# Expert-choice transposes at the end of a turn with their matmuls in the next turn; output sum on VectorE and gather semaphores per choice

**Profiler page.** How to read it: one execution, slowest core, us unless ns; L and a number is a source line. 1 busy time by engine, 2 the same in 40 slices (tenths; PEclk the granted TensorE clock), 3 DMA queues, 4 the chain that set the end, 5 groups by cost and what they waited for, 6 DMA issues and landing times. The chain is left out here.

```text
span 1803.1 us, 40346 instructions
## 1 busy us (share of the span) xinstructions
PE 1478.6 (82%) x12368; PEld 954.0 (53%) x12385; DVE 1128.1 (63%) x2870; ACT 714.0 (40%) x1429; POOL 547.4 (30%) x669
## 2 busy tenths in 40 slices
PE   2788988898888888888889827999999999676674
PEld 1244444444444444444444416788788888554553
DVE  4577666666766776766665435666665555467775
ACT  1355444454445444445445213344334444222222
POOL 4222223233223322332322114444420000255553
PEclk9899887987898888879979557999999999877777
DMA  2200100010001000100000024333321111223221
GB/s 79 75 24 7 36 31 27 15 35 29 23 17 35 29 8 33 35 29 6 29 19 13 12 72 134 106 99 104 99 76 47 47 47 41 61 78 93 85 80 49
DMA packets 64493, 88.42 MB, mean 49 GB/s; under 512 B 7587, under 2 KB 52019, under 8 KB 64438
## 3 DMA queue, kind: packets, MB, share of 16 engines
q1 hardware_dynamic: 42566, 44.95, 8.1%
q0 software_dynamic: 10176, 31.47, 5.9%
q10 hardware_dynamic: 11696, 11.27, 1.8%
HBM read 56.70 MB, written 30.97 MB: 49 GB/s over the span
## 5 line engine op out<-in xcount | busy, mean ns | idle before, releaser
L443 ACT ACTIVATE prob<-s 128x512 f32<-128x512 f32 (+1 forms) x512 | 273.7, 543 | 363.7 <-PE s L864 198.2
L569 DVE TENSOR_REDUCE negm_x<-s 128x2 f32<-128x512 f32 x256 | 171.7, 686 | 107.7 <-PE s L834 106.7
L1369 DVE CAST hid_h<-hf 128x256 bf16<-128x256 f32 x312 | 111.1, 357 | 159.0 <-ACT hf L1304 156.6
L569 DVE TENSOR_REDUCE negm_c<-s 128x2 f32<-128x256 f32 (+1 forms) x256 | 139.3, 550 | 91.1 <-PE s L836 88.9
L1426 PE MATMUL hb<-nx_h,w_h 128*128 128x256 bf16 x624 | 171.7, 275 | 12.1 <-ACT hf L1304 8.9
L1441 PE MATMUL yb<-w_h,hid_h 128*128 x624 | 170.0, 272 | 8.8 <-DVE hid_l L1372 8.1
L1304 ACT ACTIVATE hf<-hb,b 128x256 f32<-128x256 f32 x312 | 135.8, 475 | 100.5 <-PE hb L1426 79.2
L1426 PE MATMUL hb<-nx_l,w_h 128*128 128x256 bf16 x624 | 171.4, 275 | 0.0
L1426 PE MATMUL hb<-nx_h,w_l 128*128 128x256 bf16 x624 | 171.4, 275 | 0.0
L1441 PE MATMUL yb<-w_h,hid_l 128*128 x624 | 170.0, 272 | 0.0
L1441 PE MATMUL yb<-w_l,hid_h 128*128 x624 | 170.0, 272 | 0.0
(11 more groups left out here) (291 smaller groups left out, 3074.1 us busy)
## 6 DMA issues: line engine op xcount, KB each, us to landing
wf<-in_fc POOLq DMA_DIRECT2D x28, 512.0 KB, 4.3
xt<-xs SPq DMA_DIRECT2D x39, 256.0 KB, 2.7
ys<-yt ACTq DMA_DIRECT2D x39, 256.0 KB, 2.1
ctxb<-in_ctx SPq DMA_DIRECT2D x16, 512.0 KB, 3.7
res<-in_x SPq DMA_DIRECT2D x16, 256.0 KB, 2.8
u_d<-uo SPq DMA_DIRECT2D x16, 256.0 KB, 2.4
u<-u_d SPq DMA_DIRECT2D x16, 256.0 KB, 2.7
out<-out_t SPq DMA_DIRECT2D x16, 256.0 KB
```

What stands on the lines that cost most here:

```text
L443: act.activation(prob[:, n % NPT, :, lo:S], s2[n % 2][:, :, lo:S], ACT.Exp).then_inc(p_full, 1)
L569: v.tensor_reduce(negm[k][:, qq, h0:h0 + 3:2], s1[n % 2][:, :, 0:keys], AX.X, ALU.max, negate=True).then_inc(s1_free, 1)
L1369: v.tensor_copy(hid[0][:, f, :], hf[:, f % NH, :]).then_inc(s_hi, 1)
```

**Timings so far.**

| | before |
|---|---|
| median of 3 runs | 1806.62 us |
| lowest, highest | 1804.37, 1808.27 us |
| the profiled execution, its own time | 1804.86 us |
| its span in the profile | 1803.1 us |
| PE busy (TensorE matmul) | 1478.6 us, 82% |
| DVE busy (VectorE) | 1128.1 us, 63% |
| ACT busy (ScalarE) | 714.0 us, 40% |
| POOL busy (GpSimd) | 547.4 us, 30% |
| mean granted TensorE clock, share of full | 0.873 |

**Reference program.**

```python
x = x + L0_xattn(ctx, layernorm(x), b, seq)          # cross attention, 16 heads of 16
x = x + L0_ffn(layernorm(x), ...)                    # causal attention, then experts, see below
x = x + L1_xattn(layernorm(x), ctx, mask, ...)       # h = rmsnorm(.) @ W_in + b_in, plus depooled ctx rows
x = x + L1_ffn(layernorm(x), ...)                    # y = fp8(x) @ fp8(kernel) * scale, bf16; y + bias

# inside L0_ffn
x = x + causal_attention(layernorm(x)) @ Wo + bo
nx2 = layernorm(x)
logits = nx2 @ gate_W                                # 8 experts
top_vals, top_idx = top_k(logits, 2)                 # two choices per token
moe = sum over the two choices of softmax(top_vals) * expert[top_idx](nx2)
return x + moe
```

**Change tried.** In attention `c_nt` moves behind the last products of the turn, and `c_gate` becomes the work of the next turn (lag 3), between the transposes of q and those of the maxima; the banks in `T_USES` are dealt out anew, and VectorE's pieces of the choice and of the placing start one step later. In the last stage the sum that makes the output moves from GpSimd to VectorE, `ybias` is computed later in VectorE's turn, and each of the two choices has a gather semaphore of its own, so that the first add of rows waits for the first choice only.

```diff
--- before.py
+++ after.py
@@ -73,11 +73,11 @@
 
 
 T_USES = [
-    ("x_kt0", 0, 0), ("x_kt1", 0, 1), ("x_qt0", 0, 0), ("x_qt1", 0, 1), ("c_m0", 2, 0), ("c_m1", 2, 1),
+    ("x_kt0", 0, 1), ("x_kt1", 0, 0), ("x_qt0", 0, 1), ("x_qt1", 0, 0), ("c_gate", 3, 1), ("c_m0", 2, 0), ("c_m1", 2, 1),
     ("r_cnt", 3, 1), ("c_xt", 1, 0), ("c_qk0", 1, 1), ("c_v", 1, 0), ("c_qk1", 1, 1),
     ("c_kt0", 1, 0), ("c_kt1", 1, 1), ("c_qt0", 1, 0), ("c_qt1", 1, 1), ("x_m0", 0, 0), ("x_m1", 0, 1),
-    ("c_back0", 2, 0), ("c_back1", 2, 1), ("c_at", 2, 0), ("c_wo", 2, 1), ("c_nt", 2, 0), ("c_gate", 2, 1),
-    ("x_back0", 0, 0), ("x_back1", 0, 1),
+    ("c_back0", 2, 0), ("c_back1", 2, 1), ("c_at", 2, 0), ("c_wo", 2, 1), ("c_nt", 2, 0),
+    ("x_back0", 0, 1), ("x_back1", 0, 0),
 ]
 
 
@@ -482,6 +482,8 @@
                 if x:
                     evac_pairs(kt["x"], t, "x_kt1", 0, 1)
                     evac_pairs(qt["x"], t, "x_qt1", 0, 1)
+                if t.on(3):
+                    c_gate(t, 3)
                 for n in range(STEPS):
                     if c2:
                         exps("c", t, 2, n)
@@ -512,8 +514,6 @@
                         c_at(t, 2)
                 if x:
                     o_evac("x", t, 0)
-                if c2:
-                    c_gate(t, 2)
 
             run_turns(act, turn, lambda t: (split_hi("x", t, 0, "k"), split_hi("x", t, 0, "q")))
 
@@ -722,12 +722,12 @@
                         maxes("x", t, 0, n)
                     if r and n == 0:
                         r_ends(t, 3)
-                    if r and n < 4:
-                        r_choose(t, 3, n)
+                    if r and 1 <= n < 5:
+                        r_choose(t, 3, n - 1)
                     if c1 and n == 4:
                         c_center(t, 1, xh[:].unsqueeze(1), 3)
-                    if r and 6 <= n < 9:
-                        r_place(t, 3, n - 6)
+                    if r and 7 <= n < 10:
+                        r_place(t, 3, n - 7)
                     if c1 and n == 10:
                         c_center(t, 1, xin[:, parity(t.b(1))], 2)
                 if c1:
@@ -970,7 +972,7 @@
                         s2_step("c", t, 2, n)
                         if n >= 3 and n % 2:
                             pv_quad("c", t, 2, (n - 3) // 2)
-                    if t.on(3) and n == 4:
+                    if t.on(3) and n == 5:
                         r_count(t, 3)
                     if c1 and n == 6:
                         turn_over(xh, t, "c_xt", 1, lambda: passed(pe, CD1, "xh", t, 1))
@@ -1002,12 +1004,10 @@
                         turn_over(att["c"], t, "c_at", 2, lambda: (t_wait_read(pe, t, "c_back1", 2), t_wait_read(pe, t, "c_back0", 2)))
                     if c2 and n == 7:
                         c_wo(t, 2)
-                    if c2 and n == 14:
-                        turn_over(xh2, t, "c_nt", 2, lambda: passed(pe, CD2, "xh2", t, 2))
                 if x:
                     pv_quad("x", t, 0, STEPS // 2 - 1)
                 if c2:
-                    c_gate(t, 2)
+                    turn_over(xh2, t, "c_nt", 2, lambda: passed(pe, CD2, "xh2", t, 2))
                 if x:
                     back("x", t, 0)
 
@@ -1483,12 +1483,12 @@
         HD = Steps(sem("h_dve"), "xh x3")
         HA = Steps(sem("h_act"), "nt")
         GP = Steps(sem("g_pool"), "where")
-        s_yg = sem("rows_gathered")
+        s_yg = [sem(f"rows_gathered{k}") for k in range(TOPK)]
         HP = Steps(sem("s_pool"), "vv r12")
         HE = Steps(sem("h_pe"), "t h")
-        QD = Steps(sem("q_dve"), "stats aggr xb exp big sum q bias")
+        QD = Steps(sem("q_dve"), "stats aggr xb exp big sum q")
         QP = Steps(sem("q_pool"), "veps rstd")
-        QO = Steps(sem("q_pool_out"), "out")
+        QB = Steps(sem("q_dve_out"), "bias out")
         QA = Steps(sem("q_act"), "v qt y")
         QE = Steps(sem("q_pe"), "t y")
 
@@ -1517,7 +1517,7 @@
                     passed(sp, AD, "take", t, 0, 2)
                     sp.dma_start(plug[:, parity(t.b(0)), :], keep["plug_d"][bass.ds(t.b(0) * -1 + (B - 1), 1), :].partition_broadcast(P)).then_inc(s_plug, 16)
                 if t.on(3):
-                    passed(sp, QO, "out", t, 3)
+                    passed(sp, QB, "out", t, 3)
                     sp.dma_start(io["out"][bass.ds(t.b(3), 1)].rearrange("o (t p) d -> p (o t) d", p=P), out[:]).then_inc(s_out, 16)
 
             run_turns(sp, turn, lambda t: None)
@@ -1532,15 +1532,16 @@
 
                 if k == 0:
                     if t.ref - lag >= 1:
-                        pool.wait_ge(s_yg, t.b(lag) * (16 * TOPK * QT))
-                        pool.sem_inc(s_seen[pool.engine], 1)
+                        for n in range(TOPK):
+                            pool.wait_ge(s_yg[n], t.b(lag) * (16 * QT))
+                            pool.sem_inc(s_seen[pool.engine], 1)
                     pool.tensor_copy(where[:].unsqueeze(1), keep["place_y"][:, bass.ds(t.b(lag), 1), :]).then_inc(GP.sem, 1)
                     passed(pool, GP, "where", t, lag)
                     passed(pool, SD, "sum2", t, lag, 1)
                 for tt in range(QT):
                     n = k * QT + tt
                     pool.indirect_dma_start(yg[:, k, tt, :], None, keep["ys"][:, :], bass.IndirectOffsetOnAxis(where[:, n:n + 1], 0))\
-                        .then_inc(s_yg, 16)
+                        .then_inc(s_yg[k], 16)
 
             def turn(t):
                 if t.on(2):
@@ -1550,11 +1551,6 @@
                     pool.tensor_tensor(rq[:, 1, :], rq[:, 0, :], halfneg[:], ALU.pow).then_inc(QP.sem, 1)
                 if t.on(-1):
                     gather(t, -1, 0)
-                if t.on(3):
-                    passed(pool, QD, "bias", t, 3)
-                    if t.ref - 3 >= 1:
-                        pool.wait_ge(s_out, t.b(3) * 16)
-                    pool.tensor_tensor(out[:].unsqueeze(1), x3[:, parity(t.b(3))], ybias[:].unsqueeze(1), ALU.add).then_inc(QO.sem, 1)
                 if t.on(0):
 
                     passed(pool, SD, "aggr", t, 0)
@@ -1590,7 +1586,7 @@
                     act.activation(qt[:].rearrange("p k s -> p (k s)"), p_q[:].bitcast(BF16)[:, 0:2 * S], ACT.Copy).then_inc(QA.sem, 1)
                 if t.on(2):
                     passed(act, QE, "y", t, 2)
-                    passed(act, QD, "bias", t, 2, 1)
+                    passed(act, QB, "bias", t, 2, 1)
                     act.activation(y[:].rearrange("p t d -> p (t d)"), p_y[:], ACT.Copy, scale=keep["s_out"][:, 0:1]).then_inc(QA.sem, 1)
 
             run_turns(act, turn, lambda t: None)
@@ -1608,10 +1604,6 @@
                     for tt in range(QT):
                         last = v.tensor_scalar(xh[:, tt, :].unsqueeze(1), tok[tt], mvh[:, tt, 0:1], rh[:, 1, tt:tt + 1], ALU.subtract, ALU.mult)
                     last.then_inc(HD.sem, 1)
-                if t.on(3):
-                    passed(v, QA, "y", t, 3)
-                    passed(v, QO, "out", t, 3, 1)
-                    v.tensor_tensor(ybias[:], y[:], keep["bias"][:].unsqueeze(1).broadcast_to((P, QT, D)), ALU.add).then_inc(QD.sem, 1)
                 if q:
                     x3q = x3[:, parity(t.b(2))]
                     passed(v, HD, "x3", t, 2)
@@ -1629,15 +1621,19 @@
                                                           in1=here[tt], op0=ALU.mult, op1=ALU.add)
                         last.then_inc(SD.sem, 1)
 
-                    v.wait_ge(s_yg, (t.b(0) + 1) * (16 * TOPK * QT))
+                    v.wait_ge(s_yg[0], (t.b(0) + 1) * (16 * QT))
                     add_rows(0, keep["g1"])
                 if q:
                     passed(v, QD, "stats", t, 2)
                     for tt in range(QT):
                         last = v.bn_aggr(mvq[:, tt, :], stq[:, tt, :])
                     last.then_inc(QD.sem, 1)
+                if t.on(3):
+                    passed(v, QA, "y", t, 3)
+                    v.tensor_tensor(ybias[:], y[:], keep["bias"][:].unsqueeze(1).broadcast_to((P, QT, D)), ALU.add).then_inc(QB.sem, 1)
                 if a:
                     passed(v, SD, "sum1", t, 0)
+                    v.wait_ge(s_yg[1], (t.b(0) + 1) * (16 * QT))
                     add_rows(1, keep["g2"])
                     v.wait_ge(s_plug, (t.b(0) + 1) * 16)
                     passed(v, AE, "mt", t, 0, 1)
@@ -1648,6 +1644,11 @@
                     for tt in range(QT):
                         last = v.bn_stats(sth[:, tt, :], here[tt].rearrange("p o d -> p (o d)"))
                     last.then_inc(SD.sem, 1)
+                if t.on(3):
+                    passed(v, QB, "bias", t, 3)
+                    if t.ref - 3 >= 1:
+                        v.wait_ge(s_out, t.b(3) * 16)
+                    v.tensor_tensor(out[:].unsqueeze(1), x3[:, parity(t.b(3))], ybias[:].unsqueeze(1), ALU.add).then_inc(QB.sem, 1)
                 if q:
                     passed(v, QP, "rstd", t, 2)
                     for tt in range(QT):
@@ -1672,7 +1673,7 @@
```

(2 more changed lines are left out.)

**After the run.** Run time went down by 4.3%.

The changed kernel takes 1729.91 us, median of 4 runs (1720.41 to 1735.51), against 1805.49 us before in its 4 runs: 75.6 us less, a ratio of 0.9566 (95% interval 0.9534 to 0.9598). The prediction was 1756 us with a range of 1736 to 1784, so the change did more than the range allowed.

A forecast was written before the change was run, and what follows sets the result against it. TensorE was taken to pace attention, and a ring of gathers, VectorE and GpSimd the last stage. About 18 us and 36 us made 54 us off 1806.6; less 3 us of caution, 1756 us, range 1736 to 1784.

The forecast's parts named there:

- 3 us of caution: Whole kernel: 3 us taken off the 54 us summed gain, for what meets another wait.
- The attention term: Attention: TensorE's 1.6 us wait for `xh2` goes, some is given back; 1.2 us net for 16 turns, about 18 us.
- what new waits would give back: Attention: shorter transposes cover only part of ScalarE's output copy, and banks come free in another order; 1.2 us net remains.
- The gate matmuls: Attention, next turn: these matmuls (1.87 us) go between q and m transposes, where TensorE waits 0.7 us for ScalarE's copy.
- The ring: Last stage: gathers, VectorE adds, statistics, GpSimd 1/sqrt, next gather; a turn falls from 13.6 to 10.8 us.
- first leg: Last stage: from the second add to VectorE's statistics, about 3.9 us, 0.7 us of output sum included.
- The work on GpSimd behind it: Last stage: GpSimd's part of each turn after the statistics, 4.4 us.
- the transfer: Last stage: the gather's transfer time in each turn, 2.5 us.
- the number of turns and the ends: Last stage: 2.8 us less in some 12 full turns, about 1 us in short ones at either end; 36 us.
- The strongest way to a slower time: Boundary bank order costs TensorE 2 us more per turn, clock drops lengthen, VectorE's sum fills the ring; near 1820 us, slower 0.04.

**Why the direction was right and the size too small.**

The kernel became 75.6 us faster, 1805.5 to 1729.9 us; 54 us had been summed up, less 3 us of caution. The larger part came from the last stage (45.5 us in the traces, 36 predicted), mainly because its ring of gathers, adds and 1/sqrt takes 10.65 us a turn instead of 13.6; the rest came mainly from attention (24.1 us in the traces, 29.9 us in timed runs with the attention half alone; 18 predicted). In the traces the span fell by 74.8 us, about 21 us more than the sum: 9.5 of these in the last stage, 6.1 in attention, 4.1 in the experts, 1.2 elsewhere.

**The attention term: the step that failed.** The prediction took the 1.6 us that TensorE waited for `xh2` in each turn, subtracted what new waits would give back, and came to 1.2 us net a turn (over 16 turns 19 us, put down as 18), with matmuls as fast as before. Both assumptions were off, in opposite ways. The new waits gave back more than the stall: over ten turns TensorE's idle time rose from 77.2 to 85.1 us. But the same matmuls took 502.1 us of busy time instead of 537.3 us, because the granted clock went from 0.86 to 0.94. Per turn that is 3.5 us less work time and 0.8 us more idle time, 2.7 us net instead of 1.2. So the main cause in attention is TensorE's clock: in the kernel before, the short stall was followed by a stretch at 1.2 GHz (granted 0.50) in which TensorE had work all the time. Filling the stall with eight useless transposes, with the order and the wait left as they were, made the kernel 31 us faster, 1808.4 to 1777.0 us; there the stretch behind the stall ran at full clock. The stall does not do this wherever it lies: with the gate matmuls in the next turn and the stall kept, only 3 of 13 such stalls had the clock fall within 1.4 us of their end, against 13 of 13 before. The prediction even priced the gate matmuls at 1.87 us, from a row inside such a half-speed stretch; at full clock they take 1.06 us.

The Trainium skill, page "TensorE: Matmul & The Clock Gate", section "HAM oscillation — how this bites in real kernels", tells of a loop whose waits put the array back to the slow clock, so that each next piece of work begins at the slow rate. The trace of the kernel before agrees: the slice after the 1.6 us stall ran at 0.50, that after the filled stall at 1.00; where the gate matmuls had moved, most such stalls had no such stretch right behind them.

**The gate matmuls.** That they would fill a wait at the turn's boundary was right in the small (the wait there fell from 0.7 to 0.2 us), but this is not what pays: with the gate moved and the stall kept, the kernel was 7 us faster; with the transposes of `xh2` one step later, so that the stall went, and the gate kept, 31 us. The whole attention half gave 29.9 us, no more than the second of these.

**The last stage: the ring's total right, one leg of it wrong, turns and ends too small.** The ring was predicted at 10.8 us a turn and measured at 10.65 us. The prediction led its first leg from the second add through VectorE's statistics, output sum included (3.9 us). In the trace GpSimd's own queue sets this leg: the statistics are ready 0.7 us before GpSimd has issued the first choice's gathers, and from the second add to the 1/sqrt 4.2 us pass. The work on GpSimd behind it took the 4.4 us predicted, the transfer 2.0 us instead of 2.5, so the close total is in part luck. The term that was mis-sized is the number of turns and the ends: 2.8 us in 12 turns and about 2 us at the ends. All fifteen intervals between the turns' first adds gained, 196.8 to 159.4 us, which alone is 37.4 us. The start of the stage gave 2.4 us, and its end 5.6 us. Of the end, 3.0 us came after the last output sum: with the sum on GpSimd the span ended 5.5 us after it, at the end of GpSimd's closing drain of 6.5 us; with the sum on VectorE it ended 2.5 us after it. Each half was tried alone: semaphores per choice took 15.7 us off the stage, the sum on VectorE with `ybias` at its later place 26.1 us. The semaphores alone gave less than expected, 24.9 us of 28 by timed runs. VectorE's wait of 1.16 us for `y` then still stood ahead of the first add, which may be why; no run shows it apart.

VectorE's `qsum` fell from 2.21 to 0.69 us, since GpSimd no longer adds beside it, but that was no limit: with the semaphores split and the sum left on GpSimd, `qsum` stayed slow (2.08 us) and VectorE still waited behind it, 0.27 us for GpSimd and 1.16 us for `y`; with the sum on VectorE and one semaphore, `qsum` was fast and VectorE waited 2.43 us for the gathers. The Trainium skill, page "GPSIMD Engine Reference", section "8. Key points", says that GpSimd shares its SBUF interfaces with VectorE and that VectorE's instructions with two SBUF inputs contend; the trace agrees, 2.21 us beside GpSimd's sum and 0.69 us without it.

**The strongest way to a slower time** had new waits at the boundary, longer half-speed stretches and VectorE's output sum filling the last stage's ring. The new waits came, the clock did the reverse, and the sum (0.68 us) is not on the leg that sets the ring.

**What stays open.** The experts, which the change does not touch, took 450.9 us in the trace after and 453.4 to 456.5 us in all the others; no run explains these 4 us. Nor is it settled why the clock fell right behind the stall in one kernel and not behind the same stall in another, or why the clock's second fall in each turn, after the boundary, became shorter too.

**What to carry to other kernels.**

In a stage that TensorE bounds, price a stall with the granted clock behind it, not only by its own length: look at the slice after each short wait, and compare the busy time of the same matmuls, not only the waits. A stall that can't be taken away can be worth filling with spare work. Where engines form a ring, give each transfer its own semaphore and take work that nobody in the ring waits for out of the queue of the engine that starts the next transfer; count every turn and both ends, and look which engine finishes last.

**What the runs showed of the hardware.**

- In the kernel before, each stall of 1.6 us was followed within 1.4 us by a stretch at half clock; 1.10 us of work and 0.56 us of idle in its place were not. With the gate matmuls moved, 10 of 13 such stalls were not followed by one within 5 us.
- Attention of the same code took 981.7, 982.7 and 990.9 us in three traces, with half-speed time of 268, 276 and 292 us in it: its time moves with where the clock falls.
- GpSimd's closing drain lasted 6.5 us from its last output sum on, and in the six traces with that sum on GpSimd the span ended 5.5 us after the sum, against 2.5 us in the two with it on VectorE.
